# Three instead of two of eight heads as whole tables from batch 1 on

### Which function is being tuned?

```python
    def _L0_ffn_ref(x, Wq_pk, pk_keys, Wq, keys_table, values_table, Wo):
        # DIM = 64, HEADS = 8, NUM_KEYS = 64, NUM_KV = 64 ** 2, PK_TOPK = FINAL_TOPK = 16
        ...
            sim = jnp.einsum('pbnhd,pkhd->pbnhk', q, pk_keys)
            scores, idx = jax.lax.top_k(sim, PK_TOPK)
            idx0 = idx[0]
            idx1 = idx[1] * NUM_KEYS
            index = (idx0[..., :, None] + idx1[..., None, :]).reshape(b, n, HEADS, PK_TOPK * PK_TOPK)
            score = (scores[0][..., :, None] + scores[1][..., None, :]).reshape(b, n, HEADS, PK_TOPK * PK_TOPK)
            final_scores, pk_idx = jax.lax.top_k(score, FINAL_TOPK)
            final_indices = jnp.take_along_axis(index, pk_idx, axis=-1)
            final_scores = jax.nn.softmax(final_scores, axis=-1)
        ...
        q = (x @ Wq).reshape(b, n, HEADS, DIM) * DIM ** (-0.5)
        kv_scores, indices = _pk(x, Wq_pk, pk_keys)
        offsets = jnp.arange(HEADS, dtype=indices.dtype) * NUM_KV
        ind = indices + offsets[None, None, :, None]
        k = jnp.einsum('bnhk,bnhkd->bnhd', kv_scores, keys_table[ind])
        v = jnp.einsum('bnhk,bnhkd->bnhd', kv_scores, values_table[ind])
        # causal softmax attention of q over k and v, heads side by side, times Wo
```

### Which lines change?

From batch 1 on three heads are dense and five are gathered, so a batch has 20 units and 96 chunks. The number of dense heads enters the schedule: the rest of a batch's dense steps (56, 38 or 33 of 124, where it was 20 of 83) is done in its first 7 or 5 units, and the preparation of the next batch's dense work, with half of the routing that it shares these units with, is put into the four units behind them. With an odd number of gathered heads the transposes of the keys handle one head alone at the end of a tile. To make room, some buffers share memory with others: the routing norm's in the look-up buffer, the attention output's in the probabilities', the expert weights' in a norm's; the look-up buffer holds two heads instead of three.

```diff
-FARHEADS = 3
+FARHEADS = 2
...
-DENSE = 2
+DENSE = 3
 GATHER = HEADS - DENSE
...
-DENSE_AT = 6
-DENSE_REST = DENSE_STEPS * DENSE_AT // UNITS
+PREP_UNITS = 4
+DENSE_AT = [None, 7] + [5] * (B - 2)
+DENSE_REST = [None, 56, 38] + [33] * (B - 3)
...
+ROUTES_PREP = NORM_STEPS + ROUTE_STEPS // 2
...
-        look = sb("look", [P, FARHEADS * NEAR * NCAND])
-        assert FARHEADS * NEAR * NCAND >= max(ROWS * NKEY, GATHER * NEAR * NNEAR)
+        look = sb("look", [P, ROWS * NKEY])
+        assert ROWS * NKEY >= max(FARHEADS * NEAR * NCAND, GATHER * NEAR * NNEAR)
...
-        o_now = sb("o_now", [P, HEADS * D])
-        oT = sb("oT", [P, 4, P])
+        o_now, oT = prob[:, 0, :], probT[:, 0, :, :]
...
+        in_look = [look[:, TPB * D * i:TPB * D * (i + 1)].rearrange("p (j d) -> p j d", d=D) for i in range(2)]
+        NR = norm_set("r", *in_look)
+        NM = norm_set("m", sb("xc_m", [P, TPB, D]), sb("sq_m", [P, TPB, D]))
...
-        comb = sb("comb", [P, 2, TPB, EXP])
-        ymix = sb("ymix", [P, TPB, D])
+        comb = NM["sq"][:, 0, :].rearrange("p (i j e) -> p i j e", i=2, j=TPB)
+        ymix = NM["xc"]
...
+        def pairs(b):
+
+            return (heads(b) + 1) // 2
+
+        def pair_width(b, c):
+
+            return D * min(2, heads(b) - 2 * c)
...
-            at = 22
+
+
+            n_routes = (TPB - 1) * ROUTE_STEPS + NORM_STEPS
+            at = 20
...
-                   [0] * at + evenly(NORM_STEPS + (TPB - 1) * ROUTE_STEPS, UNITS0 - at)),
-                  (dense(1, 0, DENSE_STEPS - DENSE_REST), [0] * at + evenly(DENSE_STEPS - DENSE_REST, UNITS0 - at)))
+                   [0] * at + evenly(ROUTES_PREP, PREP_UNITS) + evenly(n_routes - ROUTES_PREP, UNITS0 - at - PREP_UNITS)),
+                  (dense(1, 0, DENSE_STEPS - DENSE_REST[1]),
+                   [0] * at + evenly(DENSE_PREP, PREP_UNITS)
+                   + evenly(DENSE_STEPS - DENSE_REST[1] - DENSE_PREP, UNITS0 - at - PREP_UNITS)))
...
-            rest = evenly(DENSE_REST, DENSE_AT) + [0] * (UNITS - DENSE_AT)
-            begin = [0] * DENSE_AT + evenly(DENSE_STEPS - DENSE_REST, UNITS - DENSE_AT)
+
+            def dense_lines(b):
+                at, n = DENSE_AT[b], DENSE_STEPS - DENSE_REST[b + 1] - DENSE_PREP
+                return ((dense(b, DENSE_STEPS - DENSE_REST[b], DENSE_STEPS), evenly(DENSE_REST[b], at) + [0] * (UNITS - at)),
+                        (dense(b + 1, 0, DENSE_STEPS - DENSE_REST[b + 1]),
+                         [0] * at + evenly(DENSE_PREP, PREP_UNITS) + evenly(n, UNITS - at - PREP_UNITS)))
+
             for b in range(1, B - 2):
+                at = DENSE_AT[b]
                 batch(b, (tower(b), paced(weights, UNITS)),
-                      (routing(b), evenly(TPB * ROUTE_STEPS + NORM_STEPS, UNITS)),
-                      (dense(b, DENSE_STEPS - DENSE_REST, DENSE_STEPS), rest),
-                      (dense(b + 1, 0, DENSE_STEPS - DENSE_REST), begin))
+                      (routing(b), evenly(ROUTE_STEPS, at) + evenly(ROUTES_PREP, PREP_UNITS)
+                       + evenly(n_routes - ROUTES_PREP, UNITS - at - PREP_UNITS)),
+                      *dense_lines(b))
...
-                pe.wait_ge(kv_sb, unit(b, j, 2 * c + 1) + 1)
-                pe.transpose(bank[0][:, 0:P], k_now[:, P * c:P * c + P], idf[:]).then_inc(kT_ps, 1)
+                w = pair_width(b, c)
+                pe.wait_ge(kv_sb, unit(b, j, 2 * c) + w // D)
+                pe.transpose(bank[0][0:w, 0:P], k_now[:, P * c:P * c + w], idf[:]).then_inc(kT_ps, 1)
...
-                    if h > 0 and j == 0:
+                    if j == 0:
+                        pe.wait_ge(sT_sb, passes(b, DENSE))
                         pe.wait_ge(rank_sb, passes(b, h))
...
-                        else:
-                            pe.wait_ge(v_sb, passes(b, DENSE))
+                        if u + 1 >= heads(b):
+                            pe.wait_ge(v_sb, passes(b, u + 2 - GATHER))
...
```

More of the change, by code:

```diff
@@ L210, in program, with norm_set @@
         wgT = mwork[:, 0:4, :]
-        def norm_set(tag):
+        def norm_set(tag, xc, sq):
             return dict(
-                xc=sb(f"xc_{tag}", [P, TPB, D]), sq=sb(f"sq_{tag}", [P, TPB, D]),
+                xc=xc, sq=sq,
                 s=sb(f"s_{tag}", [P, TPB]), v=sb(f"v_{tag}", [P, TPB]), y0=sb(f"y0_{tag}", [P, TPB]),
                 t=sb(f"t_{tag}", [P, TPB]), r=sb(f"r_{tag}", [P, TPB]), l=sb(f"l_{tag}", [P, TPB]))
-        NR, NM = norm_set("r"), norm_set("m")
+        in_look = [look[:, TPB * D * i:TPB * D * (i + 1)].rearrange("p (j d) -> p j d", d=D) for i in range(2)]
+        NR = norm_set("r", *in_look)
+        NM = norm_set("m", sb("xc_m", [P, TPB, D]), sb("sq_m", [P, TPB, D]))
         xt4 = dtu[0:D, :]
@@ L329, in slot_of @@
         def slot_of(b, j, hd):
-            return (j * HEADS + hd if opening(b) else UNITS0 + j * GATHER + hd) % SLOTS
+            return unit(b, j, hd) % SLOTS
         def rows_in(b, j, hd):
-            if opening(b):
-                return 16 * TOPK * ((j * HEADS + hd) // SLOTS + 1)
-            return (b - 1) * (16 * TOPK * UNITS // SLOTS) + 16 * TOPK * ((UNITS0 + j * GATHER + hd) // SLOTS + 1)
+            return 16 * TOPK * (unit(b, j, hd) // SLOTS + 1)
+        def pairs(b):
+            return (heads(b) + 1) // 2
+        def pair_width(b, c):
+            return D * min(2, heads(b) - 2 * c)
         def pair(b, j, c):
-            return j * 4 + c if opening(b) else (b - 1) * (TPB * GATHER // 2) + (TPB * 4 + j * (GATHER // 2) + c)
+            return j * 4 + c if opening(b) else (b - 1) * TPB * pairs(b) + TPB * 4 + j * pairs(b) + c
         def passes(b, h):
@@ L423, in batch @@
                     chores = [(WEIGH_AT[q], lambda q=q: weigh(b, j, hd, q)) for q in range(len(WEIGH_AT))]
-                    if u > 0 and u % 2 == 0:
-                        of = (b, j, hd // 2 - 1) if hd > 0 else (b, j - 1, n // 2 - 1)
+                    if u > 0 and hd % 2 == 0:
+                        of = (b, j, hd // 2 - 1) if hd > 0 else (b, j - 1, pairs(b) - 1)
                         chores.append((TURN_AT, lambda: turn_kT(*of)))
@@ L428, in batch @@
                     weave(lines, u, chores)
-                turn_kT(b, TPB - 1, n // 2 - 1)
+                turn_kT(b, TPB - 1, pairs(b) - 1)
             def many(*stages):
@@ L482, in schedule @@
             batch(b, (tower(b), paced(weights, UNITS)),
-                  (route(B - 1, TPB - 1), evenly(ROUTE_STEPS, DENSE_AT) + [0] * (UNITS - DENSE_AT)),
-                  (dense(b, DENSE_STEPS - DENSE_REST, DENSE_STEPS), rest),
-                  (dense(b + 1, 0, DENSE_STEPS - DENSE_REST), begin))
+                  (route(B - 1, TPB - 1), evenly(ROUTE_STEPS, DENSE_AT[b]) + [0] * (UNITS - DENSE_AT[b])),
+                  *dense_lines(b))
             store(b - 1)
             last = attend(B - 1, TPB - 1, (ao_h, B * TPB - 1))
-            batch(B - 1, (tower(B - 1), paced(weights[:-1], (TPB - 1) * GATHER) + [5, 5, ATTEND_STEPS - 10] + [0] * 3),
-                  (dense(B - 1, DENSE_STEPS - DENSE_REST, DENSE_STEPS), rest),
-                  (last, [0] * (TPB - 1) * GATHER + [0, 0, 0, 2, 2, 0]))
+            batch(B - 1, (tower(B - 1), paced(weights[:-1], (TPB - 1) * GATHER) + [5, 5, ATTEND_STEPS - 10] + [0] * (GATHER - 3)),
+                  (dense(B - 1, DENSE_STEPS - DENSE_REST[B - 1], DENSE_STEPS),
+                   evenly(DENSE_REST[B - 1], DENSE_AT[B - 1]) + [0] * (UNITS - DENSE_AT[B - 1])),
+                  (last, [0] * (TPB - 1) * GATHER + [0] * (GATHER - 2) + [2, 2]))
             store(B - 2)
@@ L560, in _ @@
                     sp.wait_ge(acc_ps, d * (PER_TAB * per_batch) + PER_TAB * (g + 1))
-                    swap = g * PER_TAB // CHUNKS % 2
+                    swap = (GATHER + g * PER_TAB // CHUNKS) % 2
                     for x in range(2):
@@ L617, in fetch @@
                     ).then_inc(landed[slot], 16)
[L619 to L623, removed]
+            for b in range(B):
                 for j in range(TPB):
-                    pool.wait_ge(ids_ready, b * TPB + (j + 1))
-                    for hd in range(GATHER):
+                    pool.wait_ge(ids_ready, b * TPB + j + 1)
+                    for hd in range(heads(b)):
                         fetch(unit(b, j, hd), slot_of(b, j, hd), j % 2, hd)
@@ L819, in turn_values @@
                 def turn_values(h):
-                    v = slice(D * (1 - h), D * (1 - h) + D)
+                    odd = (GATHER + h) % 2
+                    v = slice(D * (1 - odd), D * (1 - odd) + D)
                     pe.wait_ge(acc_sb, passes(b, h) + 1)
@@ L1081, in turn_kT @@
                 act.wait_ge(kT_ps, pair(b, j, c) + 1)
-                ac(kT[:, b % 2, c, P * j:P * j + P], bank[0][:, 0:P], ACT.Copy).then_inc(kT_sb, 1)
+                w = pair_width(b, c)
+                ac(kT[0:w, b % 2, c, P * j:P * j + P], bank[0][0:w, 0:P], ACT.Copy).then_inc(kT_sb, 1)
             def weigh(b, j, hd, q):
@@ L1158, in dense @@
```

(11 more changed lines are left out.)

### What did one profiled run look like?

The page is one execution under the profiler, slowest core; times in us unless marked ns, Lnnn a source line. Parts: engine busy times, 40 slices in busy tenths (PEclk is TensorE's granted clock), DMA queues, the critical chain, the costliest instruction groups (busy, mean ns, idle before and its releaser), DMA issues.

```text
span 4810.4 us, 61865 instructions
## 1 busy us (share of the span) xinstructions
PE 3743.3 (78%) x17581; PEld 2369.9 (49%) x17781; DVE 3107.0 (65%) x10821; ACT 2148.1 (45%) x6166; POOL 3242.3 (67%) x3222
## 2 busy tenths in 40 slices
PE   4698889995789668966798578967896788867656
PEld 3344555463456445644465345634564545545523
DVE  4466676569866788568865986678756742463165
ACT  1345454463545445543455354544454444543321
POOL 1277675477777777777777777777777777777700
PEclk9899889997989789887989798978988898877766
DMA  1011111121222212221222122211222122211200
GB/s 25 17 51 51 47 51 44 45 74 47 54 60 74 55 51 61 72 60 47 58 71 65 47 56 60 76 53 50 62 71 60 54 60 72 59 49 52 59 1 1
DMA packets 240284, 255.21 MB, mean 53 GB/s; under 512 B 183521, under 2 KB 184193, under 8 KB 239938
## 3 DMA queue, kind: packets, MB, share of 16 engines
q0 software_dynamic: 102400, 209.92, 15.7%
q1 hardware_dynamic: 129090, 31.86, 3.0%
q10 hardware_dynamic: 8448, 9.44, 0.6%
HBM read 249.93 MB, written 1.05 MB: 52 GB/s over the span
## 4 chain that ended last, share of the span: by engine, by line
PE 31%; DVE 27%; POOL 23%; issue 10%; ACT 4%; DVEq 4%; DMA 0%; another core or an unknown queue 0%; POOLq 0%; ACTq 0%
POOL rows L614 22%; PE bank L723 6%; DVE mwork L1762 5%; PE bank L690 4%; PE bank L678 4%; PE bank L794 3%; PE bank L813 3%; DVE mwork L1768 3%; ACT rows L1095 2%; DVE xzg L1716 2%; DVEq L1760 2%; DVE mwork L1759 1%; PE bank L993 1%; PE bank L854 1%; DVE look L1589 1%
## 5 line engine op out<-in xcount | busy, mean ns | idle before, releaser
L614 POOL DMA_INDIRECT rows<-in_kv_table,ids_now x3200 | 3222.1, 1007 | 1252.7 <-issue 979.1
L1095 ACT ACTIVATE rows<-rows,w_ring 128x128 f32<-128x128 f32 x3200 | 1003.0, 393 | 212.0 <-DMA rows<-in_kv_table,ids_now 211.3
L723 PEld LDWEIGHTS bank<-rows,idf 128*128 128x128 f32 x6400 | 797.6, 204 | 88.8 <-issue 73.2
L723 PE MATMUL bank<-rows,idf 128*128 128x128 f32 x6400 | 807.1, 288 | 17.8 <-ACT rows L1095 12.3
L1641 DVE SCALAR_TENSOR_TENSOR weight<-bank,weight 128x512 f32<-128x512 f32 x448 | 309.2, 690 | 570.6 <-remote 303.9
L794 PE MATMUL bank<-weight,tab 128*128 128x512 f32 x896 | 505.3, 648 | 9.8 <-DVE weight L1641 9.4
L1146 ACT ACTIVATE weight<-bank 128x512 f32<-128x512 f32 x448 | 265.5, 593 | 504.2 <-PE bank L794 474.7
L813 PE MATMUL bank<-part,pick 128*128 128x512 bf16 x1319 | 407.3, 420 | 88.5 <-DVE weight L1641 73.2
L1238 ACT ACTIVATE mwork<-dt,negA 128x512 f32<-128x512 f32 x256 | 183.5, 718 | 479.5 <-DVE mwork L1762 368.9
L1102 ACT ACTIVATE k_now<-bank 128x64 f32<-128x64 f32 x200 | 44.6, 223 | 733.9 <-PE bank L723 733.9
L944 PE MATMUL bank<-mwork,idf 128*128 128x512 f32 x512 | 318.7, 709 | 53.1 <-DVE mwork L1768 50.0
(11 more groups left out here) (302 smaller groups left out, 5852.5 us busy)
## 6 DMA issues: line engine op xcount, KB each, us to landing
rows<-in_kv_table,ids_now POOLq DMA_INDIRECT x3200
tab<-in_kv_table SPq DMA_DIRECT2D x448, 64.0 KB
mwork<-in_W_gT ACTq DMA_DIRECT2D x8, 1024.0 KB, 5.4
out<-h ACTq DMA_DIRECT2D x8, 128.0 KB, 2.0
xzg<-in_ids_by_feature SPq DMA_DIRECT2D x1, 512.0 KB, 3.6
eW<-in_L_ffn_W SPq DMA_DIRECT2D x2, 256.0 KB
wqpk<-in_L_ffn_Wq_pk SPq DMA_DIRECT2D x2, 128.0 KB
wq<-in_L_ffn_Wq SPq DMA_DIRECT2D x2, 128.0 KB
```

Source lines behind the costliest of these rows:

```text
L614: pool.indirect_dma_start(rows[:, slot, k, :], None, A["kv_table"], bass.IndirectOffsetOnAxis(ap=ids_now[:, parity, c:c + 1], axis=0),).th ...
L723: last = mm(bank[0][:, 0:2 * D], idf[:], rows[:, slot_of(b, j, hd), k, :], start=(k == 0), stop=(k == TOPK - 1))
L1095: last = ac(rows[:, slot, k, :], rows[:, slot, k, :], ACT.Copy, scale=w_ring[:, t % RING, c:c + 1])
```

### How fast was the old version?

| what | value |
|---|---|
| median of 3 runs | 4811.64 us (4807.81 to 4817.88) |
| profiled execution | 4812.27 us, span 4810.4 us |
| TensorE matmul busy | 3743.3 us (78%) |
| GpSimd busy | 3242.3 us (67%), in 3200 gathers of 1007 ns |
| VectorE busy | 3107.0 us (65%), of it 309.2 us in 448 selections of dense weights (690 ns each) |
| ScalarE busy | 2148.1 us (45%) |
| VectorE, rank work of the middle batch | 10.3 + 10.3 us in 32 operations for two heads |

### Faster or slower?

The kernel now needs 3.6% more time.

With three dense heads the kernel takes 4987.52 us (median of 4 runs, 4977.2 to 4994.74) against 4813.35 us: a ratio of 1.0361, 95% interval 1.0338 to 1.0383. It became 174 us slower.

A forecast was written before the change was run, and what follows sets the result against it. The prediction took GpSimd as the limit before the change and TensorE after it. From 4811.6 us it took 66 for six batches and 25 for the last, and added 5 for the opening: about 4726 us, range 4620 to 4870.

The forecast's parts named there:

- That GpSimd sets the pace: In a middle batch before the change, GpSimd is busy or issuing for 511 of 523 us and so bounds it.
- its 85 us per batch: Four units fewer per batch from batch 1 on take 85 us off GpSimd's path, leaving it 426 us.
- TensorE's limit: After the change TensorE bounds a middle batch, at 23.6 us per unit against GpSimd's 21.3.
- TensorE's added work: In a middle batch, 32 more chunks and rank spreading, less four units, add a net 59 us: 414 to about 473.
- the clock that was hoped for: In middle batches some of TensorE's clock is regained from 0.86, for about 505 us per batch instead of 519.
- That TensorE can be filled to 91%: TensorE reaches the opening batch's 91% busy share in middle batches, giving 519 us at the old clock; 512 was taken.
- Batches taken as alike: Each of six batches was to take 512 us, 11 us less, 66 us in all.
- Batch 0: The opening batch gets slightly more work and takes 5 us longer.
- The last batch: With no next batch's dense work, the shorter gather shows more directly, less longer dense steps at its start: about 25 us less.
- The way to slower that was named: Packed chunks over three in-order engines leave TensorE 86% full: batch 549 us, kernel about 4940; slower overall had chance 0.22.

### Why was the prediction wrong?

The forecast was 4726 us, 86 us faster; the kernel took 4987.5 us, 174 us slower, outside the range of 4620 to 4870 us.

**The main cause.** The change buys relief from gathers and pays with work on TensorE, ScalarE and VectorE, and in batches 1 to 5 there was next to nothing to buy (0 to 19 us of some 519 each). With half of all gathers left out of the kernel with two dense heads it took 4630.2 us instead of 4813.9, and GpSimd was then busy for only 194 of the 503 us of a middle batch. So some 184 us is about all that fewer gathers alone can bring. The same edit on the kernel with three dense heads gave 4969.7 us, 18 us under its 4987.5. A third dense head, with the scaling and adding up of rows in the four units that it replaces taken off, thus costs 339.5 us on the engines other than GpSimd, nearly all of it in batches 1 to 6; 184 - 18 us of relief against 339.5 us of price is the loss of 174 us. The price includes the new placement of steps and the buffers that now share memory; what the shared buffers cost by themselves was not measured.

**That GpSimd sets the pace: right as a reading, wrong as a margin.** The forecast began from a reading that holds: GpSimd worked or issued for 511 of 523 us of a middle batch, and after the change it left the chain of waits (23% to 1%). But the forecast took its 85 us per batch as time that comes free down to TensorE's limit, and never asked how long the batch would be without GpSimd. With half of the gathers left out the fifth batch (batch 4, counted from 0) took 503 us instead of 519, and the second (batch 1) 506 either way; only the last two batches had 48 and 65 us to give. An engine that is full does not mean that the others have room.

**TensorE's added work: right mechanism, too large.** 59 us of busy time per middle batch were forecast, at the old clock; 31 were measured (409.8 to 440.5 us). Part of the difference is the clock that was hoped for, which did come: 0.86 to 0.91, with the table matmuls at 619 instead of 667 ns. By the trace's groups a chunk cost 2.4 us before; 96 of them would be 230 us, and they took 213.5 (an estimate of 16 us given back).

**That TensorE can be filled to 91%: the step that failed.** The forecast turned busy time into length by taking TensorE as busy for 91% of a batch. That figure came from the opening batch (310.5 of 340 us), where the attention over all tokens gives TensorE 199 us of matmuls by itself, and it was applied to batches built otherwise. In the fifth batch TensorE was busy for 81% after the change, idle for 105 us of 545, as it had been for 109 us of 519. Gathers were not the reason: with half of them left out of the kernel before, TensorE was still busy for only 80% (401.9 of 503.1 us). The trace cut into stages shows where the time goes. While the dense heads are prepared, together with routing and the Mamba scan, VectorE is the limit (busy for 111.9 of 129.0 us) and TensorE stands at 61%: nearly half of its idle time in the batch lies there (50.6 of 104.8 us), and 40 us of that ended when VectorE was done with a step. In the other stages TensorE reaches 86 to 89%, still short of 91%. The third head lengthened both kinds: against the kernel before with half of the gathers, that stage went from 104 to 129 us (its VectorE work from 94 to 112) and the one ahead of it, with 33 instead of 20 dense steps, from 104 to 127 us, while the last, with four units fewer but denser chunks, went from 295 to 290.

**What a chunk costs.** A dense step is about one chunk. Three successive batches of the changed kernel with 142, 129 and 124 dense steps took 589, 560 and 547 us, which is 2.4 us of length per step for 1.8 us of TensorE (the same three took 505 to 506 us in the kernel before with half of the gathers, where they have equal steps). The difference is idle time of TensorE, 116 us in the first against 105 in the third. It fits the hand-offs of the chunk (matmul, exponential, matmul, selection, matmul), though these were not measured by themselves: the wait for the selection ahead of the log-weight matmuls grew from 14.3 to 25.2 us per batch, for half as many chunks again. Shrinking single links of the kernel with three dense heads showed no one link that carries the price. Two of three log-weight matmuls left out gave 149 us, VectorE's selection at an eighth of its size 87 us, and all of the third head's chunk work at an eighth of its size 145 us; these overlap and do not add up. How the rest of the 339.5 us divides between the preparation, fixed parts of instructions and waits was not measured.

**Batches taken as alike.** The forecast gave six batches 11 us of gain each, from 523 to 512 us. But those six took 502 to 522 us, 514 in the mean; at 512 us each they would have given some 15 us and not 66. Batches 1 and 2 of the changed kernel have 56 and 38 dense steps left over at their start instead of 33 and lost 83 and 41 us; batches 3 to 5 lost 26 to 28 us each, batch 6 gained 3. Batch 0 lost 21 us where 5 were forecast.

**The last batch: right, and too small.** 25 us less were forecast and 54 came. Near the end VectorE and TensorE have room (176 and 341 us of 486 busy), and there fewer gathers do shorten the kernel: with half of them the last batch took 421 us in the kernel before and 420 in the changed one, so that in this batch the exchange of gathers for a third dense head costs the other engines nothing.

**The way to slower that was named** said that the chain of a chunk over three engines leaves TensorE only 86% full, so that a middle batch takes 549 us and the kernel about 4940. The batch took 545 us, but with 440.5 us of busy time instead of 473 and 81% instead of 86%. That its number came so near is in part luck, as the two errors nearly cancel; that TensorE stays less full was right.

**Placement** is a smaller cause as far as it was tried. With the preparation of the dense heads in three units instead of four the changed kernel took 4948.5 us, in six 5075.6 us. Neither comes near the 4813 us of before. How the dense steps are divided between a batch's first units and the batch before it was not varied.

**The clock.** Leaving two of three log-weight matmuls out of the changed kernel took 43.5 us of them out of the fifth batch, but TensorE's busy time fell by only 26.4 us, as the granted clock, a mean of its two levels of 1.2 and 2.4 GHz, went from 0.91 to 0.87. The Trainium skill, in "TensorE: Matmul & The Clock Gate", Part 1, says that "the default state is throttled, and activity releases the throttle." The trace agrees: in the changed kernel the stage with TensorE 61% busy had a clock of 0.79, and the one behind it, 86% busy, 0.96. The busy share alone does not give the figure, as the stage ahead of them, 89% busy, had 0.92.

### What carries over to other kernels?

Before work is moved off a full engine, measure how long the kernel is with that engine's work halved. If the engine is then mostly idle, as here (194 of 503 us), that is about the most that relief can gain, and one run tells it. Read the fill (the busy share) that an engine can reach from the stage in which the change acts, and cut a batch into its stages first: here a VectorE-bound quarter stood inside a batch that looked bound by GpSimd and TensorE at once. Where the room lies in a few batches only (here the last two, 113 of 184 us), a change made in all of them pays its price in all of them.

### What did the runs show of the hardware that was not expected?

Work taken off TensorE did not come back in full even as busy time: with two of three log-weight matmuls left out, 26.4 of 43.5 us did. The untouched matmuls got slower with it: 619 to 655 ns for the table matmuls at a granted clock of 0.91 and 0.87. In the other direction, with half as many chunks again in a batch, each chunk cost TensorE 2.2 us instead of 2.4, at 0.91 instead of 0.86.
